# A graph layer's node tile stored in two halves instead of one

## What was changed

The store of a tile, one DMA of all four rows of each partition (4 KB contiguous), becomes two DMAs of two rows each (2 KB contiguous). Before, SyncE waited for both sums and then issued the store; now it waits for the first sum and issues the first half, then waits for the second and issues the second. Each half adds 16 to the semaphore of the buffer, so all waits on it count 32 for a tile. The last tile, of 3 rows in 112 partitions, is stored as two rows and one.

```diff
             def store_y(n, u):
-                if isinstance(n, int) and n == FULL:
-                    sp.dma_start(out_rest, y_out[u][0:RP, 0:RJ, :]).then_inc(s_store[u], 16)
-                else:
-                    sp.dma_start(out_groups[n], y_out[u][:, :, :]).then_inc(s_store[u], 16)
+                p, j = nodes(isinstance(n, int) and n == FULL)
+                rows = out_rest if isinstance(n, int) and n == FULL else out_groups[n]
+                for half in range(2):
+                    sp.wait_ge(s_y, n * 2 + half + 1)
+                    hold(sp)
+                    at = slice(2 * half, min(j, 2 * half + 2))
+                    sp.dma_start(rows[:, at, :], y_out[u][0:p, at, :]).then_inc(s_store[u], 16)
...
                     load_x(n + 2, u)
-                sp.wait_ge(s_y, n * 2 + 2)
-                hold(sp)
                 store_y(n, u)
...
-                sp.wait_ge(s_store[u], 16 * (TILES // 2))
+                sp.wait_ge(s_store[u], 32 * (TILES // 2))
...
-                pool.wait_ge(s_store[u], i * 16)
-                pool.wait_ge(s_store[1 - u], (i - 1 + u) * 16)
+                pool.wait_ge(s_store[u], i * 32)
+                pool.wait_ge(s_store[1 - u], (i - 1 + u) * 32)
...
-                        dve.wait_ge(s_store[u], i * 16)
+                        dve.wait_ge(s_store[u], i * 32)
```

More of the change, by code:

```diff
@@ L562, in _ @@
             for u in range(2):
-                pool.wait_ge(s_store[u], 16 * (TILES // 2))
+                pool.wait_ge(s_store[u], 32 * (TILES // 2))
             for m in range(TILES - LAG, TILES):
@@ L980, in _ @@
                 for u in range(2):
-                    dve.wait_ge(s_store[u], 16 * (TILES // 2))
+                    dve.wait_ge(s_store[u], 32 * (TILES // 2))
                 def stage(i, k):
```

## The program it belongs to

```python
h = jnp.maximum(_layernorm(x, axis=-1), 0.0)          # x: 50000 x 256, float32
# for each of 12500 edges (src, dst), 8 heads of 32:
q, k, v = h @ Wq + bq, h @ Wk + bk, h @ Wv + bv
e = edge_attr @ We
alpha = sum(q[dst] * (k[src] + e), axis=-1) / sqrt(32)
alpha = softmax of alpha over the edges of one dst
out = segment_sum((v[src] + e) * alpha, dst)
return x + out + h @ Ws + bs
```

## Where the time went without the edit

| | us |
|---|---|
| median of 3 runs | 1081.24 (1077.1 to 1082.47) |
| the profiled execution | 1081.76, its span 1079.7 |
| PE busy | 986.6 (91%) |
| DVE (VectorE) busy | 979.5 (91%) |
| POOL (GpSimd) busy | 832.3 (77%) |
| ACT (ScalarE) busy | 593.0 (55%) |
| chain that ended last, share of DMA x_in<-in_x | 19% |

### One profiled run, no edit

The page is one execution under the profiler, slowest core; times in us unless marked ns, Lnnn a source line. Parts: engine busy times, 40 slices in busy tenths (PEclk is TensorE's granted clock), DMA queues, the critical chain, the costliest instruction groups (busy, mean ns, idle before and its releaser), DMA issues.

```text
span 1079.7 us, 26875 instructions
## 1 busy us (share of the span) xinstructions
PE 986.6 (91%) x6465; PEld 864.1 (80%) x6465; DVE 979.5 (91%) x2580; ACT 593.0 (55%) x1375; POOL 832.3 (77%) x705
## 2 busy tenths in 40 slices
PE   0799999999999999999999899999999999999993
PEld 0688888888888888888888788888888887888883
DVE  3799999999999999999999899999999998999993
ACT  0656656565565655656556456556565564556551
POOL 3568787888878878778887778787888877887872
PEclk9999999999999999999999999999999999999996
DMA  4245444454544545545454445454454544454431
GB/s 133 96 139 179 152 167 163 155 182 151 181 161 162 188 143 188 157 167 172 156 190 154 150 154 183 146 192 159 168 180 153 189 157 161 147 189 153 174 127 54
DMA packets 90530, 171.95 MB, mean 159 GB/s; under 512 B 26679, under 2 KB 53170, under 8 KB 90520
## 3 DMA queue, kind: packets, MB, share of 16 engines
q1 hardware_dynamic: 71456, 122.82, 33.1%
q0 software_dynamic: 18816, 48.88, 14.8%
q10 hardware_dynamic: 248, 0.14, 0.0%
HBM read 97.85 MB, written 64.20 MB: 150 GB/s over the span
## 4 chain that ended last, share of the span: by engine, by line
DVE 29%; DMA 21%; issue 21%; PE 14%; ACT 6%; SPq 3%; DVEq 3%; POOL 1%; ACTq 1%; POOLq 0%
DMA x_in<-in_x 19%; DVE bn L784 5%; DVE bn L781 4%; DVE weighted L883 3%; DVE eT_low L814 3%; DVE final L909 2%; PE ps_y L1051 2%; ACT normed L611 2%; ACT edge_normed L602 2%; DVE carry_to L836 2%; DVE breaks L840 2%; ACT hT_edge_high L636 2%; SPq L342 2%; DVE y_out L805 2%; PE ps_hT L1037 1%
## 5 line engine op out<-in xcount | busy, mean ns | idle before, releaser
L475 POOL DMA_INDIRECT x_edge<-in_x,rows_now x192 | 203.1, 1058 | 125.1 <-issue 75.4
L507 POOL TENSOR_TENSOR x_bs<-x_in,bs_all 128x1024 f32<-128x1024 f32 x98 | 235.0, 2398 | 5.1 <-issue 2.6
L1051 PE MATMUL ps_y<-w_qs_high,hT_high 128*128 128x256 f32 (+1 forms) x782 | 218.0, 302 | 0.0
L611 ACT ACTIVATE normed<-x_in,shift,rstd 128x256 f32<-128x256 f32 x391 | 211.2, 588 | 0.0
L1051 PE MATMUL ps_y<-w_qs_low,hT_high 128*128 128x256 f32 (+1 forms) x782 | 201.2, 281 | 0.0
L649 ACT ACTIVATE k_sb<-ps_kv 128x256 f32<-128x256 f32 x98 | 37.5, 383 | 249.7 <-PE ps_kv L1094 249.7
L1051 PEld LDWEIGHTS ps_y<-w_qs_high,hT_high 128*128 128x128 f32 (+1 forms) x782 | 148.9, 190 | 13.4 <-issue 0.6
L1056 PE MATMUL ps_y<-w_qs_high,hT_low 128*128 128x256 f32 (+1 forms) x782 | 154.7, 280 | 0.0
L1051 PEld LDWEIGHTS ps_y<-w_qs_low,hT_high 128*128 128x128 f32 (+1 forms) x782 | 148.8, 190 | 0.0
L781 DVE BATCH_NORM_STATS2 bn<-x_in 128x6 f32<-128x512 f32 x196 | 130.0, 705 | 20.4 <-DMA x_in<-in_x 19.6
L463 POOL TENSOR_TENSOR rstd<-var_eps,minus_half 128x6 f32<-128x6 f32 x98 | 134.5, 1373 | 15.6 <-DVE var_eps L788 11.0
(11 more groups left out here) (124 smaller groups left out, 2446.6 us busy)
## 6 DMA issues: line engine op xcount, KB each, us to landing
x_in<-in_x SPq DMA_DIRECT2D x97, 512.0 KB
out_rows<-y_out SPq DMA_DIRECT2D x97, 512.0 KB, 2.7
rows_out<-final SPq DMA_DIRECT2D x92, 128.0 KB, 1.9
dst_row<-dst_table SPq DMA_DIRECT2D x98, 65.0 KB, 3.1
x_edge<-in_x,rows_now POOLq DMA_INDIRECT x192
rows_now<-tile_rows SPq DMA_DIRECT2D x96, 2.0 KB, 2.1
e_in<-in_edge_attr,rows_now POOLq DMA_INDIRECT x96
out_rows<-rows_out,rows_now POOLq DMA_INDIRECT x92, 2.4
```

The source lines that it names most:

```text
L475: pool.indirect_dma_start(out=to, out_offset=None, in_=table[:, :], in_offset=bass.IndirectOffsetOnAxis(ap=rows[:, k:k + 1], axis=0), boun ...
L507: pool.tensor_tensor(x_bs[u][0:p, 0:j, :], x_in[u][0:p, 0:j, :], bs_all[0:p, :].unsqueeze(1).to_broadcast([p, j, D]), ALU.add)\
L611: done = act.activation(normed[u][0:p, j, :], x_in[u][0:p, j, :], ACT.Relu, scale=rstd[u][0:p, 2 + j:3 + j], bias=shift[u][0:p, 2 + j:3 + j])
L1051: pe.matmul(at, hT[j][:, k, c, 0:p], w_qs[part][:, c, D:2 * D], start=c == 0 and part == 0, stop=False)
```

## Measured

New time over old: 1.0189, so slower.

The changed kernel took 1099.74 us (median; 1094.72 to 1109.19), the kernel before 1080.99 us (1077.1 to 1082.47): a ratio of 1.0189 with a 95% interval of 1.0103 to 1.0276 (here and below the ratio is taken over all executions, so it is not exactly that of the two medians). Beside the kernel before on another chip the same changed kernel took 1097.9 us (1097.6 to 1098.7) against 1077.63, a ratio of 1.0193 (1.0173 to 1.0214). The change costs about 20 us, 0.2 us in each of 98 steps. No engine got slower at its work: the page after has VectorE busy for 981.3 us (979.5 before) and TensorE for 985.0 (986.6). What grew is waiting.

The account below looks back on a forecast made before the run. The prediction took a tile's pace to be set by a chain through VectorE, 91% busy, and the load of x_in. It summed 1081.2 + 2 (load delayed) - 0.5 (earlier last store) to about 1083 us, range 1076 to 1108.

Parts of the forecast that it names:

- the early half can be issued 2.2 us after the load of x_in: On SyncE: the first sum ends at 519.67, so the first half can be issued near 519.9, the load being at 517.74.
- SyncE's later issues keep their place: SyncE, idle between 518.1 and 522.0, takes one added issue of 0.36 us; the index load and everything behind it lose 0 us.
- the earlier end of the store gives 0.5 us back: At the end of the kernel, after the last tile: the store ending earlier gains perhaps 0.5 us.
- mostly served first: On SyncE's queue: the load of x_in, issued before the early half, mostly goes first, costing 0 to 0.1 us a tile.
- the 0 to 0.1 us that was allowed: Delay of the x_in load by the early half, for each of 98 tiles; some 2 us after slack.
- the sum is 1083 us: Whole kernel: 1081.2 + 2 - 0.5, about 1083 us.
- The 2 us: Whole kernel: cost of the early half sharing with the x_in load over 98 tiles, some 2 us after slack.
- no engine is listed as waiting for a store: In the list of waits of the kernel before: no engine waits for a store's end, 0 us to gain there.
- The strongest rival: Store and x_in load share DMA engines evenly: 0.65 us in roughly 49 tiles, 32 us, 1113 us; slower by over 0.5%: 0.38.
- the outcome that had a chance of 0.38 against 0.52: Whole kernel: slower by over 0.5% had a chance of 0.38, within 0.5% had 0.52.

## Afterwards

### Why the prediction's range held and its sum did not

The main cause of the 1.9% is the gather of the edge attributes, whose landing the early half delays. Issued early, the first half of the store is in flight together with it; the three gathers of a step then land 5.81 us after the issue of the x_in load instead of 5.24, VectorE's next statistics on x_edge, which wait for all three on one semaphore, have only 0.53 us of margin (the time from that landing to where they would start anyway), and so they start late by 0.114 us in the mean step, 11 us over 98 steps. With the edge attributes counted on a semaphore of their own, so that these statistics no longer wait for them, and the gathers still as late, the changed kernel took 1.0066 of the time before, against 1.0193 with the wait: 14 of about 21 us come back (10 to 18 by the intervals). The same edit on the kernel before gave a ratio of 1.0019 (0.9999 to 1.0040), nothing that can be measured. With both half stores issued only after the second sum, the gathers landed at 5.25 us again and the ratio was 1.0072 (1.0043 to 1.0100).

Point by point:

- That the early half can be issued 2.2 us after the load of x_in, and SyncE's later issues keep their place: right. It is issued 2.3 us after the load on the mean, and in the steps shown the index load follows the end of the second sum by 1.04 us as it did by 1.06.
- That the earlier end of the store gives 0.5 us back after the last tile: not so. The last store is issued 19.7 us before the end of the span, and what ends last are the scatters of final.
- That the load, ahead of the early half on SyncE's queue, is mostly served first: right. With nothing ahead of it the first packet of a store starts 0.86 us after its issue, behind the load 1.34 us, and only 9% of the load's packets start after that one. The load's last packet ends 4.06 us after its issue, 4.03 before. The statistics on x_in start 0.054 us later after the load's issue, 5 us over 98 steps and inside the 0 to 0.1 us that was allowed; with both half stores issued after the second sum they start 0.073 us later, so the early bytes are not the reason. The Trainium skill, "DMA: Bandwidth & Descriptors", section "Queues, rings and completion order", says that each DMA engine takes descriptors of one queue in ring order; the trace agrees with it here.
- That all this costs 0 to 0.1 us for each tile, some 2 us after slack, so that the sum is 1083 us: the step that failed. The 2 us was a choice within 0 to 10, and the sum weighed x_in alone. The gathers were named as sharing the engines, with 346 to 419 GB/s, but they were given no time of landing and no consumer. They are on GpSimd's queue, where no order protects them from a store on SyncE's: between 3.5 and 4.5 us after the load's issue they move 166 KB instead of 244. The Trainium skill, "DMA: Bandwidth & Descriptors", section "Queues, rings and completion order", has each DMA engine take turns between the queues that have work, which fits these numbers. The term of 2 us measured about 20, of which the gathers, put at nothing, were 11 by the trace and 14 by the run without the wait.
- That no engine is listed as waiting for a store: true, and it bears on gains alone. What the early bytes displaced had hardly a place in the list of waits of before either: 3 single waits of 1.2 to 2.3 us, as in the other steps the margin of 0.53 us never ran out. A list of waits shows margins that are used up, not those about to be.
- The strongest rival, even sharing between store and load of x_in, at 1113 us, had the right mechanism, sharing, and the wrong victim. It also counted 0.65 us in 49 tiles, where the list of waits has 44. The time lay between it and the sum, inside the range, and in the outcome that had a chance of 0.38 against 0.52. That the range held is luck: its upper end was drawn for a load that is pushed back, and what filled it was a gather that no term named.

What stays open is the last third, 0.5 to 0.7%: 1.0066 with the wait taken out, 1.0072 with both half stores issued after the second sum. VectorE's waits for the load of x_in, 19.6 us in 44 times before, came to 30.1 us in 60 in the latter; they are 25.4 to 30.1 us in the four traces whose half stores have packets of 2 KB and 19.6 to 23.5 in the four with 4 KB. Why is not shown. The load's last packet ended at much the same time in both (4.03 to 4.10 us after its issue with 2 KB and, in the three with 4 KB where it can be told, 3.98 to 4.05), and a kernel that differed from the one before in the semaphore alone had the statistics on x_in 4.531 us after the load's issue, not 4.489, as late as in the change (4.543 and 4.528). Halves by partitions, with packets of 4 KB and both issued after the second sum, took 1.0054 (1.0035 to 1.0073), but lost their time elsewhere, with slow packets and 29.9 us of waits of GpSimd for late indices. Packet size, the second issue and the later end of the store were not told apart.

### What to carry to other kernels

Before a store is issued earlier, list every transfer that is in flight at the new place, on all queues, with its landing and the margin to its first reader, not only the one that waits today. Here the order within the queue protected the load issued ahead, and nothing protected the gathers on another queue: 0.6 us of delay met 0.5 us of margin, and 0.4 us of delay, in a run with 256 KB early in larger packets, cost only a fifth as much. A semaphore shared by three gathers made the reader of two of them wait for the third: count only on what is read.

### What the runs showed of the hardware

- Stores of 64 partitions are not alike. With 4 KB packets, those from partitions 0 to 63 took 0.32 us each (median) and those from 64 to 127 took 0.16, as in a store of all 128 partitions. It was so whether the lower half was issued first or last. The Trainium skill, "SBUF — State Buffer", section "Door 1: The DMA port swizzle", says that either half reaches 8 of the 16 ports; the lower half agrees with that, at twice the packet time, and the upper half does not.
- A packet of 2 KB from all 128 partitions took 0.085 us on the mean with the change and 0.087 us with both halves late, and one of 4 KB 0.163 us, so halving the packets adds 4 to 7% of engine time to the store (2 x 0.085 / 0.163 and 2 x 0.087 / 0.163), 0.01 us in each 4 KB.
